# One kernel for a transformer layer with routed experts: token loads, casts, elu sums, stores, weight loads, scatters and routed tiles at other places in the order

**Trace summary.** The page is one execution under the profiler, slowest core; times in us unless marked ns, Lnnn a source line. Parts: engine busy times, 40 slices in busy tenths (PEclk is TensorE's granted clock), DMA queues, the critical chain, the costliest instruction groups (busy, mean ns, idle before and its releaser), DMA issues.

```text
span 3824.1 us, 48820 instructions; the slowest of 8 cores (3738.1 to 3824.1 us)
## 1 busy us (share of the span) xinstructions
PE 3141.0 (82%) x17702; PEld 1650.4 (43%) x17968; DVE 1026.6 (27%) x2105; ACT 897.2 (23%) x1505; POOL 423.4 (11%) x428
## 2 busy tenths in 40 slices
PE   1678767787547879999999769989888888999998
PEld 0233333333223334444444324566666666654444
DVE  2345454454221011111211211222111121234433
ACT  1345444444220221222212101111111111111000
POOL 0011011111010000000000320011111111112210
PEclk9899888898778989999999879999999999999999
DMA  7454566454467996677878771144244344346543
GB/s 136 91 101 94 124 113 113 108 99 83 136 145 153 219 210 125 127 123 134 142 130 178 239 251 50 56 133 132 71 127 132 114 122 127 90 148 215 193 133 109
DMA packets 323630, 509.07 MB, mean 133 GB/s; under 512 B 215875, under 2 KB 232259, under 8 KB 310726
## 3 DMA queue, kind: packets, MB, share of 16 engines
q1 hardware_dynamic: 286550, 317.12, 30.5%
q0 software_dynamic: 36848, 188.81, 25.2%
HBM read 591.76 MB, written 247.99 MB: 220 GB/s over the span
## 4 chain that ended last, share of the span: by engine, by line
PE 58%; SPq 14%; DMA 11%; another core or an unknown queue 4%; issue 3%; DVE 3%; DVEq 3%; ACT 2%; ACTq 1%; POOLq 0%; POOL 0%
PE ps L845 12%; PE ps L833 11%; PE ps L890 10%; SPq L658 8%; PE ps L937 7%; PE ps L902 5%; SPq L556 4%; PE ps L921 4%; PE ps L760 3%; DMA s_x<-x2s 3%; DMA yT<-s_ys 3%; PE ps L748 2%; DMA xa<-x 1%; DVEq L1155 1%
## 5 line engine op out<-in xcount | busy, mean ns | idle before, releaser
L833 PE MATMUL ps<-x2T,wfc 128*128 128x512 bf16 x1997 | 448.0, 381 | 75.3 <-DMA x2T<-s_x 42.9
L845 PE MATMUL ps<-wpj,hid 128*128 128x512 bf16 x2004 | 457.8, 384 | 34.6 <-DMA wpj<-s_pj 23.5
L921 PE MATMUL ps<-yT,weg 128*128 128x256 bf16 x2496 | 301.7, 282 | 100.2 <-DMA yT<-s_ys 96.4
L833 PEld LDWEIGHTS ps<-x2T,wfc 128*128 128x128 bf16 x2048 | 197.8, 98 | 305.2 <-issue 77.5
L845 PEld LDWEIGHTS ps<-wpj,hid 128*128 128x128 bf16 x2048 | 197.4, 99 | 277.4 <-issue 55.0
L921 PEld LDWEIGHTS ps<-yT,weg 128*128 128x128 bf16 x2496 | 249.0, 101 | 152.7 <-issue 109.5
L921 PE MATMUL ps<-yT,weu 128*128 128x256 bf16 x2496 | 278.9, 273 | 0.0
L890 PE MATMUL ps<-yT,wsu 128*128 128x512 bf16 x1012 | 245.5, 385 | 35.5 <-issue 25.6
L937 PE MATMUL ps<-wed,mid 128*128 128x512 bf16 x1209 | 270.2, 382 | 4.7 <-issue 1.8
L890 PE MATMUL ps<-yT,wsg 128*128 128x512 bf16 x994 | 243.4, 384 | 33.4 <-issue 18.5
L1056 ACT ACTIVATE mid<-ps 128x256 bf16<-128x256 f32 x312 | 119.5, 383 | 629.2 <-PE ps L921 629.2
(11 more groups left out here) (128 smaller groups left out, 2807.6 us busy)
## 6 DMA issues: line engine op xcount, KB each, us to landing
s_yo<-io SPq DMA_DIRECT2D x78, 512.0 KB, 2.7
io<-s_x SPq DMA_DIRECT2D x44, 512.0 KB
s_ys<-zero SPq DMA_DIRECT2D x1, 19968.0 KB, 121.1
xa<-x SPq DMA_DIRECT2D x32, 512.0 KB, 10.3
xo<-x SPq DMA_DIRECT2D x32, 512.0 KB, 11.3
s_r<-xo SPq DMA_DIRECT2D x32, 512.0 KB, 12.9
xr<-s_r SPq DMA_DIRECT2D x32, 512.0 KB, 7.2
s_x<-xr SPq DMA_DIRECT2D x32, 512.0 KB, 5.6
```

Of the source, the lines that this page charges most:

```text
L833: mm = tensor.matmul(out=ps[b][:], lhsT=wfc[:, w0:w0 + 128], rhs=cols(x2T, c), start=c == 0, stop=c == NCH - 1)
L845: tensor.matmul(out=ps[b][:], lhsT=cols(hid, c, j), rhs=wpj[:, c * DM + half * 512:c * DM + half * 512 + 512], start=c == 0, stop=False)
L921: mm = tensor.matmul(out=ps[b][:, 0:TS], lhsT=w[:, c * DM + f * 128:c * DM + (f + 1) * 128], rhs=y[:, c * TS:(c + 1) * TS], start=c == 0, ...
```

**Starting point.**

| | before |
|---|---|
| median of three runs | 3962.43 us (3815.75 to 4124.63) |
| the profiled execution: its time, the span of its slowest core | 3825.67 us, 3824.1 us |
| TensorE matmul busy | 3141.0 us, 82% |
| VectorE, ScalarE, GpSimd busy | 1026.6, 897.2, 423.4 us |
| mean granted TensorE clock, slowest core | 0.936 |
| mean DMA rate | 133 GB/s |

**Task.**

```python
def layernorm(x, w=1, b=0): m = mean(x); return (x - m) / sqrt(var(x) + 1e-5) * w + b
def attn(x):                      # x: [8, 4096, 1024]; H = 16 heads of D = 64
    xn = layer_norm(x, ln1_w, ln1_b)
    q, k, v = (xn @ w.T + b).reshape(B, N, H, D)        # q_w, k_w, v_w
    q, k = elu(q) + 1.0, elu(k) + 1.0
    kv = einsum('bhnd,bhne->bnde', k, v)                # per token: over its heads
    attn = einsum('bhnd,bnde->bhne', q, kv) / einsum('bhnd,bnd->bhn', q, k.sum(axis=heads))[..., None]
    x = x + (attn.transpose(0, 2, 1, 3).reshape(B, N, C) @ o_w.T + o_b)
    h = gelu(layer_norm(x, ln2_w, ln2_b) @ fc_w.T + fc_b)      # 1024 -> 4096
    return x + (h @ proj_w.T + proj_b)
def ffn(x):                       # 8 experts, top 2, and a shared MLP of width 2048
    scores = softmax(x @ router_w); combine = top-2 scores scattered to [N, 8]
    routed = einsum('enh,ne->nh', (silu(x @ gate_w[e]) * (x @ up_w[e])) @ down_w[e], combine)
    shared = silu(x @ shared_gate_w) * (x @ shared_up_w) @ shared_down_w
    return shared + routed
x = x + attn(layernorm(x))
x = x + ffn(layernorm(x))
```

**Modification.**

- Start: the first block's tokens are loaded into xo, all four tiles at once, instead of in pairs into xa; the casts of wa wait for them, and those of q and k are split in halves of 512 columns. The low parts of the bias rows (`low`) are computed later.
- Casts: 22 casts (16 of the MLP's weights, 6 of the shared MLP's) start in stage A at u = 3, 7, 11 of blocks 1 to 7, where there were 16 at u = 0 and 8 of all blocks; the other 24 start in stage B.
- elu sums: VectorE's part of `qk` is a step of its own (`qe`), behind the next q or k tile.
- x2s stores are started by ScalarE instead of SyncE.
- Drain of stage A: wfc and wpj are loaded in pieces as their space comes free, x2T is loaded ahead of two of the wfc pieces, and the first `fc` tiles are spread otherwise.
- Scatters: no longer all at f = 4 of the first shared block, but one for each f of the early blocks.
- Routed tiles: all eight `eg` before the `ed` of the tile before, and the load of the next tile's yT at the head of the tile.

```diff
@@ -34,7 +34,8 @@
     "s1": dict(dve=1, pool=1),
     "n1": dict(dve=1),
     "xt": dict(pe=1, act=1),
-    "qk": dict(pe=1, act=1, dve=1),
+    "qk": dict(pe=1, act=1),
+    "qe": dict(dve=1),
     "v": dict(pe=1, act=1),
     "m1": dict(pe=2, dve=2),
     "m2": dict(pe=1, dve=1),
@@ -70,21 +71,22 @@
     s = []
 
 
-    s += [("lx", 0, 0), ("s1", 0, 0), ("s1", 0, 1), ("n1", 0, 0), ("n1", 0, 1)]
-    s += [("lx", 0, 1), ("s1", 0, 2), ("s1", 0, 3), ("n1", 0, 2), ("n1", 0, 3)]
-    s += [("xt", 0, k) for k in range(4)]
+    s += [("lxo", 0, j) for j in range(NT)] + [("wq",)]
+    s += [("s1", 0, j) for j in range(NT)] + [("n1", 0, j) for j in range(NT)] + [("low",)]
+    s += [("xt", 0, k) for k in range(4)] + [("lx", 1, 0)]
     norm = {1: [("lx", 0)], 3: [("s1", 0)], 5: [("s1", 1), ("n1", 0)], 7: [("n1", 1), ("lx", 1)],
             10: [("s1", 2)], 12: [("s1", 3), ("n1", 2)], 14: [("n1", 3)]}
     for b in range(nb + 1):
         c = b - 1
-        if b == nb:
-            s += [("wf0",), ("lb", 0)]
-        ahead = [("fc", 0, oc) for oc in range(NFC0)] if b == nb else []
         for u in range(NU):
             if b < nb:
                 s.append(("qk", b, u))
+                if u > 0:
+                    s.append(("qe", b, u - 1))
             else:
-                s += ahead[u * NFC0 // NU:(u + 1) * NFC0 // NU]
+                s.append(("fc", 0, u))
+                if u == 14:
+                    s.append(("wp", 0))
             if c >= 0:
                 if u % 2 == 0:
                     s.append(("m1", c, u // 2))
@@ -92,7 +94,7 @@
                     s.append(("m2", c, u - 2))
                 if u >= 6 and u % 4 == 2:
                     s.append(("at", c, (u - 6) // 4))
-                if u in (4, 6, 8, 10):
+                if c > 0 and u in (4, 6, 8, 10):
                     s.append(("lxo", c, (u - 4) // 2))
             if c > 0:
                 if u == 0:
@@ -100,19 +102,29 @@
                 if u in (2, 4):
                     s.append(("x2t", c - 1, 1, (u - 2) // 2))
             if b + 1 < nb:
-                s += [(e[0], b + 1, e[1]) for e in norm.get(u, [])]
+                s += [(e[0], b + 1, e[1]) for e in norm.get(u, []) if (b, e) != (0, ("lx", 0))]
         if b < nb:
-            s.append(("qkm", b))
+            s += [("qe", b, NU - 1), ("qkm", b)]
+        if b == nb - 1:
+            s.append(("wf0",))
         for j in range(NT):
             for half in range(2):
                 if c >= 0 and j == 0:
                     s.append(("m2", c, NU - 2 + half))
                 if b < nb:
                     s.append(("v", b, j, half))
+                elif j == 0:
+                    s.append(("fc", 0, NU + half))
             if c >= 0 and j == 0:
                 s.append(("at", c, NT - 1))
+        if b == nb - 1:
+            s.append(("lb", 0))
         if b < nb:
             s.append(("v3", b))
+        if b == nb - 1:
+            s.append(("wf1",))
+        if b == nb:
+            s += [("fc", 0, NU + 2), ("wp", 1)]
         if c >= 0:
             s += [("o", c, 0), ("s2", c, 0), ("o", c, 1), ("s2", c, 1)]
         if b + 1 < nb:
@@ -122,10 +134,14 @@
         if b + 1 < nb:
             s += [("xt", b + 1, 2), ("xt", b + 1, 3)]
         if c >= 0:
-            s += [("x2t", c, 0, 0), ("o", c, 3), ("s2", c, 3), ("x2t", c, 0, 1), ("n2", c, 2)]
-    s += [("n2", nb - 1, 3), ("x2t", nb - 1, 1, 0), ("x2t", nb - 1, 1, 1)]
-
-    s += [("B0",)] + [("lr", 0, j) for j in range(NT)]
+            s += [("x2t", c, 0, 0), ("o", c, 3), ("s2", c, 3)]
+            if b == nb:
+                s += [("wf2",), ("wp", 2), ("fc", 0, NU + 3)]
+            s += [("x2t", c, 0, 1), ("n2", c, 2)]
+    s += [("n2", nb - 1, 3)] + [("fc", 0, oc) for oc in range(NU + 4, NFC0 - 1)]
+    s += [("x2t", nb - 1, 1, 0), ("x2t", nb - 1, 1, 1), ("fc", 0, NFC0 - 1)]
+
+    s += [("wp", 3)] + [("lr", 0, j) for j in range(NT)]
     after = {0: [("n3", 3), ("lr", 3)], 2: [("yt", 2)], 4: [("yt", 3), ("rt", 2)], 6: [("rt", 3)], 8: [("ra",)], 13: [("rb",)]}
     for b in range(nb):
         for oc in range(NFC0 if b == 0 else 0, MLP // 128):
@@ -165,8 +181,10 @@
                 if i < early and rows and (i > 0 or f > 5):
                     s.append(rows.pop(0))
                 if f == (12 if i == early - 1 else 4):
-                    s += rows + nxt
-                    rows = []
+                    if i == early - 1:
+                        s += rows
+                        rows = []
+                    s += nxt
             s += [("lio", "sd", i, 0), ("lio", "sd", i, 1)]
             for j in range(NT):
                 s.append(("sd", i, j))
@@ -176,11 +194,10 @@
                     s.append(("lio", "sd", i, j + 2))
         else:
 
-            s += [("eg", i, 0), ("eg", i, 1)]
+            s += nxt
+            s += [("eg", i, f) for f in range(NCH)]
             if i > 0:
                 s += [("ed", i - 1, j) for j in range(TS // 128)]
-            s += [("eg", i, f) for f in range(2, NCH)]
-            s += nxt
             s += [("eu", i, f) for f in range(NCH)]
             if i == ntile - 1:
                 s += [("ed", i, j) for j in range(TS // 128)]
...
@@ -396,20 +413,18 @@
         with nc.Block() as block:
             @block.gpsimd
             def _(gpsimd):
-                for k in range(4):
-                    gpsimd.dma_start(out=wa[:, k * NCH * DM:(k + 1) * NCH * DM], in_=wa_i[k][:, :]).then_inc(cast_a[k], 16)
                 gpsimd.memset(mhalf[:], -0.5)
 
 
-                gates = [("qk", b, u) for b in range(nb) for u in (0, NU // 2)]
+                gates = [("qk", b, u) for b in range(1, nb) for u in (3, 7, 11)]
                 casts = {}
-                for n in range(16):
-                    casts.setdefault(gates[n * len(gates) // 16], []).append(("mlp", n))
-                gates = [("fc", 0, NFC0), ("pj", 0, 0), ("pj", 0, 2)]
+                for n in range(22):
+                    casts.setdefault(gates[n * len(gates) // 22], []).append(("mlp", n) if n < 16 else ("experts", n - 16))
+                gates = [("pj", 0, 2)]
                 for b in range(1, nb):
                     gates += [("fc", b, 0), ("fc", b, 16), ("pj", b, 0), ("pj", b, 2)]
-                for n in range(30):
-                    casts.setdefault(gates[n * len(gates) // 30], []).append(("experts", n))
+                for n in range(24):
+                    casts.setdefault(gates[n * len(gates) // 24], []).append(("experts", 6 + n))
                 last_row = gpsimd.to_reg(NE * 128 - 1)
                 for st in steps:
                     kind, bpo = st[0], base("pool", st)
@@ -429,7 +444,17 @@
                             dst, src = ((s_eg, eg_i), (s_eu, eu_i), (s_ed, ed_i))[n % 3]
                             rows = slice((n - 6) // 3 * 128, (n - 6) // 3 * 128 + 128)
                             gpsimd.dma_start(out=dst[rows, :], in_=src[rows, :]).then_inc(cast_e, 16)
-                    if kind == "s1":
+                    if kind == "wq":
+
+                        for j in range(NT):
+                            gpsimd.wait_ge(ld_xo[j], 16)
+                        for half in range(2):
+                            for k, done in ((0, cast_q), (1, cast_k)):
+                                gpsimd.dma_start(out=mkap(wa[:], [[DM, NCH], [1, 512]], off=k * NCH * DM + half * 512),
+                                                 in_=mkap(wa_i[k], [[DM, NCH], [1, 512]], off=half * 512)).then_inc(done, 16)
+                        for k, done in ((2, cast_v), (3, cast_o)):
+                            gpsimd.dma_start(out=wa[:, k * NCH * DM:(k + 1) * NCH * DM], in_=wa_i[k][:, :]).then_inc(done, 16)
+                    elif kind == "s1":
 
                         b, j = st[1:]
                         gpsimd.wait_ge(dve_done, end("dve", st))
...
@@ -505,28 +530,26 @@
                         b, jp = st[1:]
                         for jl in range(2):
                             n = 2 * b + jp
-                            if n > 0:
+                            if n > 2:
                                 sync.wait_ge(dve_done, end("dve", ("n1", (n - 1) // 2, (n - 1) % 2 * 2 + jl)))
                             r0 = b * TB + (2 * jp + jl) * 128
                             sync.dma_start(out=xa[jl][:], in_=x_in[r0:r0 + 128, :]).then_inc(ld_xa[jl], 16)
-                        if n == 0:
-
-                            sync.wait_ge(low_done, 1)
-                            for k in range(3):
-                                sync.dma_start(out=brow[32 * k + 1:32 * k + 2, :],
-                                               in_=ob[0][32 * k:32 * k + 1, :]).then_inc(ld_low, 16)
+                    elif kind == "low":
+
+                        sync.wait_ge(low_done, 1)
+                        for k in range(3):
+                            sync.dma_start(out=brow[32 * k + 1:32 * k + 2, :],
```

(127 more changed lines are left out.)

**Effect.** New time over old: 0.933, so faster.

| | before | after |
|---|---|---|
| median, ten runs each in the comparison | 3872.54 us (3789.17 to 4162.51) | 3590.54 us (3541.84 to 3913.71) |
| ratio of the times, after to before | | 0.933, 95% interval 0.926 to 0.940 |
| the profiled execution: its time, span of its slowest core | 3825.67, 3824.1 us | 3602.89, 3601.3 us |

The account below looks back on a forecast made before the run. TensorE was taken to bound the kernel, busy 3141 of 3824 us, so only its idle time could go: 90 + 25 + 65 + 65 + 85 = 330 us, 3826 to 3496, plus some 40 for 3535 us, range 3430 to 3680.

Parts of the forecast that it names:

- the start: Before the first tiles: TensorE's 73.2 us wait for xh shortens with tokens ahead of the casts, q and k halved; 25 us.
- the routed tiles: Routed experts' tiles: loading yT at the head of a tile, 6.9 us earlier, removes most of TensorE's 96.4 us wait; 85 us.
- the attention blocks: To about 974 us: x2s stores on ScalarE's queue and the separate elu sum cut TensorE's 138.8 us wait for ob; 90 us.
- the passage: From attention to MLP: earlier loads into free space save about 65 of 95.6 us waiting for x2T, wfc and wpj.
- Casts: Attention stage: six larger casts moving in limit its gain; packed casts filling DMA engines could mean about 4050 us; slower 0.02.
- Scatters: Early shared blocks: 32 scatters at one place make SyncE wait in order; spread over three blocks they cost little; 65 us.

**Why the prediction was right in its direction and range, and where its sum missed.**

The prediction put five gains together, 330 us, added some 40 us for the spread of the runs, and gave 3535 us with a range of 3430 to 3680. The kernel took 3590.54 us as a median, and 0.933 (0.926 to 0.940) of the time before, about 255 us of the 3817 us that the runs behind this ratio took before. The range held, and not by the sum alone: without the 40 us the forecast would have been 3496. Two of the five terms, the start and the routed tiles, were clearly off; the attention blocks and the passage behind them came out right together, but not each for the reason given.

**The main cause of the measured outcome** is that TensorE lost waits in the attention blocks and the passage behind them: from the first q tile to the first `pj` tile (the MLP's second matmul) the kernel took 897 us instead of 1039 (medians of the cores), 141 us, more than half of the gain. The larger part hangs on two edits. With the store of x2s, the transposed output of the second norm, started by SyncE again and the elu sum behind its own tile, 89 of these 141 us came back; with the store alone put back it was 49, with the elu sum alone 21 (standard error 12 to 15 us each, an estimate from the scatter over the cores). With the weight loads of the passage put back alone, 33 us came back in the last block and behind it; the two overlap, as the store put back alone costs 30 us in this part. What is left of the 141 is not attributed: with the old gates of the casts the first seven blocks took 678 us and with the new 683, which the scatter does not tell apart.

**Attention, 90 us predicted, 72 us in the first seven blocks: right mechanism, nearly right size.** The prediction said that ScalarE's wait for the x2s store kept VectorE's ob, the normalized output of the mixing, and with it TensorE. ScalarE's 117.9 us of wait vanished, TensorE's wait for ob fell from 138.8 to 71.4 us, and the first seven blocks shrank by 72 us. The store was late for two reasons. Each block has two such stores, and ScalarE waited for the first: SyncE, busy starting the small v3 loads, started it 5.5 to 11.7 us after x2s was written in the six blocks with a wait, and it then took 14.3 to 19.4 us to land. On ScalarE's queue it starts after 0.1 us and lands in 5.0 to 6.6 us. The prediction read a median of 7.2 us as the landing of this store; that median is over both kinds, and the second stores landed in 3.8 to 4.9 us. After the change these take 12.2 to 63.5 us, and nothing waits for them, so the median over all is still 6.9 us.

The Trainium skill, page "DMA: Bandwidth & Descriptors", section "Rules for kernel authors", says that starting DMAs from several engines brings no bandwidth, since all use the same 16 DMA engines, and saves only the time of issuing them. The traces agree in part: the stores, 8.39 MB, now stand under a queue of their own, and what the first ones gained in landing the second ones lost again. But for the store that was waited for, more than the issuing time was saved, as its landing became 8 to 14 us shorter.

The sum of elu stands behind the next tile now; put back alone it cost 18 us of the seven blocks, the store alone 19, both together 53. Neither of the two single numbers is resolved by itself (standard error about 12 us); the 53 is.

**Start, 25 us predicted, 9 us lost: the failed step.** It took the early tokens for what the first tiles waited for. The tokens did come early: VectorE's first statistics ran at 9.7 us instead of 42.5. But GpSimd computes the inverse root behind a drain, and the casts of wa, the attention weights, stand ahead of the drain in both kernels. That drain ended when the last cast had landed: at 60.8 us with the landing at 60.5 before, and at 76.9 us with 76.6 after. Since the casts now wait for the tokens, they start at 15 instead of 2 us, and all that hangs on the drain moved back with them. The trace of before showed this idle time of 56.7 us ahead of the inverse root, and the prediction did not look for it. With the drain moved ahead of the casts the inverse root started at 20.3 us, and the first q tile at 32.8 us.

**Passage, 65 us predicted for the waits for x2T, wfc and wpj: more was gained, and partly by something else.** It took 72 us less from the first q tile of the last block to the first `pj` tile. x2T (42.9 us) and wfc (29.2) had kept TensorE there; 4.2 us of wfc are left. The wait for wpj (23.5 us) stood behind the first `pj` tile, and the MLP stage from there on took 962 instead of 983 us, 21 less. So 93 us went against the 65 predicted. But with the loads of the passage put back alone only 33 us came back up to the first `pj` tile and 8 in the MLP stage, while the x2s store put back alone cost 30 us here: the prediction had counted that store in the attention stage. Attention and passage together were forecast at 155 us and gave 165; that the two errors nearly cancel is luck. The prediction did not see either that four early pieces of wfc would stand ahead of the v tiles' stores on SyncE's queue: these stores landed in up to 31.5 us, and the last block's way to its last v tile is 11 us longer than with the old passage.

**Casts.** The prediction feared that six more casts in the attention stage would cost its waits. Block 6, where they stand, took 114 us against 99 with the old gates (and 114 before the change), but the MLP stage, relieved of them, took 962 instead of 984 us. With the old gates the wait for wpj was back at 23.7 us although its loads stood at their new, earlier places. So these 21 us, which the prediction counted under the earlier loads, needed the moved casts.

**Scatters, 65 us predicted, 52 us measured: right.** With all of them at one place again the stretch from the first shared tile to the first routed tile took 307 us instead of 258: SyncE waits there in order, and the loads for the first `sd` tiles stand behind.

**Routed tiles, 85 us predicted, about 18 to 28 us measured: the other missed term.** The wait of 96.4 us for yT did go, but a wait of 68.3 us for weg took its place. The prediction looked at the queue that loads yT and not at GpSimd's, which loads the experts' weights. There weg of the next tile stands behind wed of this one, and that waits for the `ed` before, which the new order puts behind all eight `eg`; in one tile `eg` ended at 2309.6 us, weg was started at 2318.8, 9.3 us later, and was needed at 2323.4. With weg started first the wait was gone. From the first `eg` to the last `eu` the tiles took 924 us before, 902 in the changed kernel and 808 with weg first. So the new order is worth some 117 us if GpSimd's queue follows it, and the change as made reached a fifth of that.

Against 330 us, then: start -9, attention 72, passage with the wpj wait 93, scatters 52, tiles 18, together 226 us by medians of the cores. The ratio gives about 255; the stretches of the changed kernel are those of one execution of 3602.89 us, and the runs behind the ratio took 3541.84 to 3585.47. The distance from 330 to 226 is mainly the tiles (67 us) and the start (34 us), with 18 of attention and 13 of the scatters, less the 28 that the passage gave more.

**What to carry to other kernels.**

When steps take another place in the order, walk through every queue that processes this order, also those that only start loads: a load that waits for a step now later holds back all loads behind it, as wed held weg. A wait that is removed gains only down to the next one: ask for each buffer of the stage when its load can start and how long it takes, and count only the difference. A median over all transfers of a tile can hide the one that is waited for: here it stood at 7 us, while the stores that ScalarE waited for went from 14 to 19 us down to 5 to 7. Before counting on earlier data, follow the whole chain to its consumer, with the idle time of side engines in it; an idle GpSimd of 57 us marked "issue" at the start of a profile was the start's real limit.

**What the runs showed of the hardware that was not expected.**

- GpSimd's drain, standing behind the casting DMAs that GpSimd itself had started (four before, six in the changed kernel), ended 0.3 us after the last of them had landed in both kernels (60.78 for 60.5 us, 76.94 for 76.6 us), and the instruction behind it ran at 20.28 us once the drain stood ahead of them. So it was the drain that held it, and not work of GpSimd for the casts. Starting the DMAs cost GpSimd only 0.5 to 1.1 us each.
- Starting DMAs takes SyncE's time as well: 21 of the small v3 loads took 16.01 us, some 0.76 us each, and a store that was ready stood behind them for 6.4 us.
- A store started from ScalarE's queue landed in 5.0 to 6.6 us in each of six blocks, while the small v3 loads were being started on SyncE's; the same store on SyncE's queue behind these loads took 14.3 to 19.4 us in one kernel and 8.0 to 28.7 in another. The runs do not separate the other queue from the start that is 6 to 12 us earlier.
- In a stretch in which TensorE was busy 18.75 of 76 us its mean granted clock was 0.56, close to the lower of the two levels (1.2 of 2.4 GHz); it was 0.81 where it was busy 41.91 of 76, and 0.93 with 65.34 of 76 once the scatters were spread. The work around it ran a little slower too: from the first shared tile to the first routed one, TensorE was busy 259.6 us with 1170 matmuls before and 254.0 us with 1167 after (core 0).
